# Sparsemax thresholds by a matrix of means on TensorE, in a grid of 15 steps, with scores by strips of 32 rows

**Profiler page.** The page is one execution under the profiler, slowest core; times in us unless marked ns, Lnnn a source line. Parts: engine busy times, 40 slices in busy tenths (PEclk is TensorE's granted clock), DMA queues, the critical chain, the costliest instruction groups (busy, mean ns, idle before and its releaser), DMA issues. The chain is left out here.

```text
span 3063.3 us, 53084 instructions
## 1 busy us (share of the span) xinstructions
PE 2518.6 (82%) x20664; PEld 1440.0 (47%) x20692; DVE 1995.4 (65%) x3937; ACT 1478.3 (48%) x3061; POOL 585.1 (19%) x565
## 2 busy tenths in 40 slices
PE   6888879999599889988997999879978994565654
PEld 3555546666344344444553444445654652333332
DVE  7889845555578555546764555478874236999993
ACT  6676557777332222222333444458862332455553
POOL 2343411111100033324440000011114012000000
PEclk9899989999799989998997999989987997677766
DMA  2000010000000000001000000020011111000000
GB/s 62 2 2 2 2 41 5 8 5 4 4 1 1 33 2 2 1 20 36 12 5 20 1 1 1 0 94 12 9 48 40 37 37 37 11 15 21 21 14 11
DMA packets 41995, 51.99 MB, mean 17 GB/s; under 512 B 9291, under 2 KB 30868, under 8 KB 40724
## 3 DMA queue, kind: packets, MB, share of 16 engines
q1 hardware_dynamic: 39700, 44.39, 4.6%
q0 software_dynamic: 2048, 4.20, 0.5%
HBM read 39.39 MB, written 9.18 MB: 16 GB/s over the span
## 5 line engine op out<-in xcount | busy, mean ns | idle before, releaser
L130 POOL TENSOR_TENSOR l_rstd<-l_moments,const_minus_half 128x4 f32<-128x4 f32 x88 | 97.8, 1111 | 1080.8 <-DVE l_moments L124 1075.9
L804 DVE TENSOR_REDUCE l_top<-l_ring 128x8 f32<-128x1024 f32 x128 | 150.8, 1221 | 79.5 <-PE l_ring L638 79.3
L3246 DVE SCALAR_TENSOR_TENSOR l_mix<-l_decay,l_cb 128x1024 f32<-128x1024 f32 x128 | 172.7, 1360 | 34.9 <-ACT l_decay L3124 33.9
L3124 ACT ACTIVATE l_decay<-l_p_ring 128x1024 f32<-128x1024 f32 x128 | 130.1, 1023 | 95.6 <-PE l_p_ring L2998 94.0
L350 ACT ACTIVATE l_probs<-l_probs,l_minus_top 128x128 f32<-128x128 f32 x512 | 156.8, 393 | 33.5 <-DVE l_minus_top L410 33.5
L2277 DVE TENSOR_TENSOR l_hidden<-l_act_out,l_p_spread 128x512 f32<-128x512 f32 x128 | 85.8, 684 | 103.9 <-ACT l_act_out L2113 103.4
L1209 DVE TENSOR_REDUCE l_minus_top<-l_p_score 128x4 f32<-128x1024 f32 x64 | 78.2, 1224 | 105.9 <-PE l_p_score L1037 102.2
L1939 PE MATMUL l_p_out<-l_hidden,w_wd 128*128 128x512 f32 x256 | 135.1, 610 | 13.0 <-DVE l_hidden L2277 11.8
L1921 PE MATMUL l_p_gate<-l_h_t,w_wg 128*128 128x512 f32 x256 | 136.7, 617 | 0.2 <-issue 0.2
L2113 ACT ACTIVATE l_act_out<-l_p_gate,w_eb 128x512 f32<-128x512 f32 x128 | 86.5, 686 | 104.4 <-PE l_p_gate L1921 103.9
L753 ACT ACTIVATE l_probs_t<-l_ring 128x1024 f32<-128x1024 f32 x64 | 62.0, 1022 | 149.2 <-PE l_ring L662 149.2
(11 more groups left out here) (534 smaller groups left out, 6450.4 us busy)
## 6 DMA issues: line engine op xcount, KB each, us to landing
l_c_t<-in_ctx_t SPq DMA_DIRECT2D x24, 256.0 KB, 2.8
l_rows_in<-l_zero SPq DMA_DIRECT2D x1, 2432.0 KB
l_tile_h<-l_rows_in SPq DMA_DIRECT2D x38, 64.0 KB, 1.9
l_rows_out<-l_tile_y SPq DMA_DIRECT2D x38, 64.0 KB, 1.5
w_mask<-in_mask SPq DMA_DIRECT2D x1, 2048.0 KB, 9.2
w_wg<-in_l2f_wg SPq DMA_DIRECT2D x1, 2048.0 KB
w_wu<-in_l2f_wu SPq DMA_DIRECT2D x1, 2048.0 KB
w_wd<-in_l2f_wd SPq DMA_DIRECT2D x1, 2048.0 KB
```

The lines of the kernel that those rows point to most:

```text
L130: return nc.gpsimd.tensor_tensor(rstd[:, :], moments[:, :, 1], minus_half[:, 0:moments.shape[1]], ALU.pow)
L804: nc.vector.tensor_reduce(top[:, b % 2, half * HALF:(half + 1) * HALF, 0], s, AX.X, ALU.max)\
L3124: nc.scalar.activation(decay[:, g % RING, :, :], p_ring[slot % 2][:, :, :], ACT.Exp).then_inc(evicted, 1)
L3246: nc.vector.scalar_tensor_tensor(mix[:, g % RING, :, :], decay[:, g % RING, :, :], 1.0, bcast(cb[:, i % 2, n // 4, :], [T, QH, T], 1), ALU ...
```

**Starting point.**

| what | us |
|---|---|
| median of 3 runs | 3069.98 |
| lowest and highest | 3069.30 and 3070.27 |
| profiled execution, own time | 3065.05 |
| profiled execution, span | 3063.3 |
| TensorE busy | 2518.6 (82%) |
| VectorE busy | 1995.4 (65%) |
| ScalarE busy | 1478.3 (48%) |
| GpSimd busy | 585.1 (19%) |

**Reference program.**

```python
def sparsemax(z):
    S = z.shape[-1]                                   # 32
    z_sorted = -jnp.sort(-z, axis=-1)
    cum = jnp.cumsum(z_sorted, axis=-1)
    k = jnp.arange(1, S + 1, dtype=z.dtype)
    support = 1.0 + k * z_sorted > cum
    k_sup = jnp.sum(support, axis=-1, keepdims=True)
    cum_sel = jnp.take_along_axis(cum, k_sup - 1, axis=-1)
    tau = (cum_sel - 1.0) / k_sup.astype(z.dtype)
    return jnp.maximum(z - tau, 0.0)
...
scores = jnp.einsum('blhe,bshe->bhls', queries, keys)
A = sparsemax(scale * scores)
out = jnp.einsum('bhls,bshd->blhd', A, values)
...
x = x + _L3_attn_ref(_layernorm(x, axis=-1), ...)     # sparsemax attention
x = x + _L3_xattn_ref(_layernorm(x, axis=-1), ...)    # cross attention with a dropout mask
x = x + _L3_ffn_ref(_layernorm(x, axis=-1), ...)      # quantized product
```

**Change tried.** The running sum, the multiplication and their two grid steps go. Instead the sorted rows of a block are transposed on TensorE (four transposes of 128 x 128 into one bank), ScalarE copies them to memory and subtracts 1 from the first rank of every row on the way, and TensorE multiplies them with a block matrix `mean_of` (1/r where the row's rank is at most r, in the same block of 32), so that every rank's candidate for tau stands in PSUM. VectorE then takes the maximum there, block by block, in steps that also hold the next group's sort. The two banks `p_hq` and `p_quant` are shared with the queries and the quantized product. A group now starts every 15 steps; the sort rotates over three buffers, the queries are kept for three groups, and the offsets of the other work on the grid move. The scores of a block are made by 16 products over strips of 32 rows (four heads each, one bank a strip) in place of four products over 128 rows.

```diff
-        SCAN, INVERSE, TAU = SORTED, SORTED + 1, SORTED + 2
-        PERIOD = TAU + 1
-        BEFORE, BEHIND, IN_CROSS, IN_QUANT = -12, TAU + 1, TAU + 13, TAU + 25
+        PERIOD = SORTED
+        BEFORE, BEHIND, IN_CROSS, IN_QUANT = -16, SORTED + 7, SORTED + 16, SORTED + 32
...
-            return (srt[(n - 1) % 2][:, :, :] if n else z[:, :, :]), srt[n % 2][:, :, :]
+            m = SORTED * k + n
+            return (srt[(m - 1) % 3][:, :, :] if n else z[:, :, :]), srt[m % 3][:, :, :]
...
                 def turn_h(k):
                     pe.wait_ge(normed[SPARSE], k + 1)
+                    if k >= 2:
+                        pe.wait_ge(ranked_t_ready, 4 * (k - 2) + 3)
...
                     for u in range(GROUP):
-                        nc.tensor.matmul(p_s[u][:, :], q_t[:, k % 2, u * T:(u + 1) * T], keys[:, :, :], start=True, stop=True)\
-                            .then_inc(scored, 1)
+                        for b in range(4):
+                            made = nc.tensor.matmul(p_s[b][:, u * T:(u + 1) * T], q_t[strip(b), k % 3, u * T:(u + 1) * T],
+                                                    keys[strip(b), 4 * b:4 * b + 4, :], start=True, stop=True)
+                            if u == GROUP - 1:
+                                made.then_inc(scored, 1)
+
+                def turn_ranked(k, u):
+                    if u == 0:
+                        pe.wait_ge(sorted_ready, k + 1)
+                        pe.wait_ge(kept, len(KEEPS) * (k + 1))
+                    if u == 1 and k >= 3:
+                        pe.wait_ge(quant_scaled, k - 2)
+                    if u >= 2:
+                        pe.wait_ge(ranked_t_ready, 4 * k + u - 1)
+                    ranked = step_buffers(k, SORTED - 1)[1]
+                    for b in range(4):
+                        row = u * HEADS + 4 * b
+                        last = nc.tensor.transpose((p_hq, p_quant)[u % 2][:, b * T:(b + 1) * T], ranked[:, row:row + 4, :],
+                                                   const["ident"][:, :])
+                    last.then_inc(ranked_turned, 1)
+
+                def averages(k, u):
+                    pe.wait_ge(ranked_t_ready, 4 * (k + 1))
+                    if u >= 1:
+                        pe.wait_ge(reduced, 4 * k + u)
+                    for b in range(4):
+                        last = nc.tensor.matmul(p_quant[:, b * T:(b + 1) * T], ranked_t[:, u, b * T:(b + 1) * T],
+                                                w["mean_of"][:, :], start=True, stop=True)
+                    last.then_inc(averaged, 1)
...
                 def turn_quant(k):
                     pe.wait_ge(rounded, k + 1)
+                    pe.wait_ge(reduced, 4 * min(k + 3, NG))
...
                 for g in range(FIRST, END):
+                    for u in range(GROUP):
+                        if (k := group_at(g, SORTED + u // 2)) is not None:
+                            turn_ranked(k, u)
+                        if (k := group_at(g, SORTED + 2 + u)) is not None:
+                            averages(k, u)
                     if (k := group_at(g, BEHIND)) is not None:
                         turn_tau(k)
...
                     for b in range(4):
-                        if (k := group_at(g, BEHIND + 3 + b)) is not None:
+                        if (k := group_at(g, BEHIND + 3 + b // 2)) is not None:
                             weigh(k, b)
-                    if (k := group_at(g, BEHIND + 8)) is not None:
+                    if (k := group_at(g, BEHIND + 6)) is not None:
                         project(k)
-                    if (k := group_at(g, BEHIND + 10)) is not None:
+                    if (k := group_at(g, BEHIND + 7)) is not None:
                         turn_out(k)
...
-                    if (k := group_at(g, BEFORE + 5)) is not None:
-                        scores(k)
...
+                    if (k := group_at(g, BEFORE + 5)) is not None:
+                        scores(k)
...
+                def copy_ranked(k, u):
+                    act.wait_ge(ranked_turned, 4 * k + u + 1)
+                    nc.scalar.activation(ranked_t[:, u, :], (p_hq, p_quant)[u % 2][:, :], ACT.Identity, bias=w["minus_first"][:, 0:1])\
+                        .then_inc(ranked_t_ready, 1)
...
                     if m >= 1:
                         act.wait_ge(kept, len(KEEPS) * k + m)
+                    elif k >= 1:
+                        act.wait_ge(ranked_turned, 4 * k)
...
-                    nc.vector.memset(starts[:, :, :], 1.0).then_inc(kv_ready, 1)
...
+                    if n == 1 and k >= 1:
+                        dve.wait_ge(kept, len(KEEPS) * k)
+                    if n == 2 and k >= 1:
+                        dve.wait_ge(ranked_turned, 4 * k)
...
-                def scan(k):
-                    dve.wait_ge(kept, len(KEEPS) * (k + 1))
-                    order.then(nc.vector.tensor_tensor_scan(flat(sums), flat(starts[:, :, :]), flat(ranked), 0.0, ALU.mult, ALU.add))
-
-                def inverse():
-                    order.then(nc.vector.scalar_tensor_tensor(ranked, sums, 1.0, bcast(w["inv"][:, :], [T, ROWS, S], 1),
-                                                              ALU.subtract, ALU.mult))
-
-                def threshold(k):
-                    nc.vector.tensor_reduce(minus_tau[:, :, :, 0:4].rearrange("p u b i -> p (u b) i"),
-                                            ranked.rearrange("p (n i) e -> p n i e", i=4), AX.X, ALU.max, negate=True).then_inc(tau_ready, 1)
-                    dve.wait_ge(tau_ready, k + 1)
+                def threshold(k, u):
+                    dve.wait_ge(averaged, 4 * k + u + 1)
+                    nc.vector.tensor_reduce(minus_tau[:, u, :, 0:4], p_quant[:, :].rearrange("p (b i e) -> p b i e", b=4, i=4),
+                                            AX.X, ALU.max, negate=True).then_inc(reduced, 1)
...
-                    if (k := group_at(g, SCAN)) is not None:
-                        scan(k)
-                    if (k := group_at(g, INVERSE)) is not None:
-                        inverse()
-                    if (k := group_at(g, TAU)) is not None:
-                        threshold(k)
-                    if (k := group_at(g, BEHIND + 11)) is not None:
+                    for u in range(GROUP):
+                        if (k := group_at(g, SORTED + 3 + u)) is not None:
+                            threshold(k, u)
+                    if (k := group_at(g, BEHIND + 8)) is not None:
                         add_output(k)
```

More of the change, by code:

```diff
@@ L3403, in sparse_cross_quantized @@
         h_t = [L.sbuf(f"h_t{n}", [D, GROUP * T]) for n in range(2)]
-        q_t = L.sbuf("q_t", [D, 2, GROUP * T])
+        q_t = L.sbuf("q_t", [D, 3, GROUP * T])
         scaled_bq = L.sbuf("scaled_bq", [D, 1])
@@ L3412, in sparse_cross_quantized @@
         z = L.sbuf("z", [T, ROWS, S])
-        srt = [L.sbuf(f"srt{n}", [T, ROWS, S]) for n in range(2)]
-        starts = L.sbuf("starts", [T, ROWS, S])
+        srt = [L.sbuf(f"srt{n}", [T, ROWS, S]) for n in range(3)]
+        ranked_t = L.sbuf("ranked_t", [T, GROUP, GROUP * T])
         minus_tau = L.sbuf("minus_tau", [T, GROUP, 4, S])
@@ L3457, in sparse_cross_quantized @@
         z_ready = L.sem("z_ready")
-        tau_ready = L.sem("tau_ready")
+        sorted_ready = L.sem("sorted_ready")
+        ranked_turned = L.sem("ranked_turned")
+        ranked_t_ready = L.sem("ranked_t_ready")
+        averaged = L.sem("averaged")
+        reduced = L.sem("reduced")
         tau_turned = L.sem("tau_turned")
@@ L3581, in scores @@
                     for u in range(GROUP):
-                        nc.tensor.matmul(p_s[u][:, :], q_t[:, k % 2, u * T:(u + 1) * T], keys[:, :, :], start=True, stop=True)\
-                            .then_inc(scored, 1)
+                        for b in range(4):
[25 more added lines that the diff above has]
+                    last.then_inc(averaged, 1)
                 def turn_tau(k):
-                    pe.wait_ge(tau_ready, k + 1)
+                    pe.wait_ge(reduced, 4 * (k + 1))
                     for u in range(GROUP):
@@ L3592, in turned_scores @@
                     pe.wait_ge(tau_t_ready, k + 1)
-                    pe.wait_ge(z_ready, GROUP * min(k + 2, NG))
+                    pe.wait_ge(z_ready, GROUP * min(k + 3, NG))
                     for b in range(4):
-                        nc.tensor.matmul(p_s[b][:, :], keys[strip(b), 4 * b:4 * b + 4, :], q_t[strip(b), k % 2, :],
+                        nc.tensor.matmul(p_s[b][:, :], keys[strip(b), 4 * b:4 * b + 4, :], q_t[strip(b), k % 3, :],
                                          start=True, stop=False)
@@ L3755, in copy_queries, with copy_scores @@
                     act.wait_ge(proj, k + 1)
-                    nc.scalar.activation(q_t[:, k % 2, :], p_hq[:, :], ACT.Identity, bias=scaled_bq[:, 0:1], scale=scale)\
+                    nc.scalar.activation(q_t[:, k % 3, :], p_hq[:, :], ACT.Identity, bias=scaled_bq[:, 0:1], scale=scale)\
```

(46 more changed lines are left out.)

**Estimate beforehand.** VectorE was taken to bound the last stage. Seven periods losing 36 us, some 6 us back at the end and about 2 us from the start gave minus 32 us: 3038 us, 8 times in 10 between 3022 and 3055.

**Outcome.** New time over old: 0.983, so faster.

The changed kernel takes 3020.22 us (median of 4 runs, 3013.83 to 3021.23) against 3070.12 us: a ratio of 0.983 (95% interval 0.9813 to 0.9847), 50 us less.

A forecast was written before the change was run, and what follows sets the result against it.

The forecast's parts named there:

- The trade per group: Last stage, VectorE: scan, multiplication and wide maximum, 9.0 us a group, go; four maxima, 2.8 us, come; net 6.2 us.
- which engine bounds, and that TensorE has room: Settled period: VectorE bounds, busy 50.6 of 54.7 us; TensorE, given up to 13 us more, and ScalarE still have room.
- The forecast's way to a slower kernel: Chain through TensorE and ScalarE makes VectorE wait 8 us more a period; time about 3088 us; chance of slower 0.07.
- a period loses about 5.2 us: Settled period, one group's sort to the next: 6.2 us less VectorE work, less 1 us of added waiting.
- about 4 us of waits a period stay: VectorE's waits in a period were to stay about 4 us, with 1 us added for the sorted rows' transposes.
- seven lose 36 us: Eight groups give seven periods from sort to sort, each losing about 5.2 us, 36 us together.
- an end that only gets longer: Drain after the last group: nothing hides its new chain, so some 6 us of the gain go back.
- the new chain: Last group's transposes, means and maxima through TensorE, ScalarE and VectorE: 15.5 us against 9.0 before.
- returns about 2 us: Start of the last stage: no filling of the starts tile and quicker scores make it about 2 us shorter.

**Why the forecast fell short.**

**The main cause.** The kernel is 50 us faster because VectorE, which bounds the sparsemax stage, no longer makes the threshold. With only the threshold put back on VectorE, the rest of the change left in, the kernel took 3077.3 us against 3020.2: 57 us, and 7 us more than the old kernel. VectorE's busy time from the first sort to the end was 403.0 us in that kernel and 350.9 in the changed one, so 52 of the 57 us are its work. The trade per group was 9.0 us of running sum, multiplication and wide maximum for four maxima of 0.692 us, as forecast to the tenth. The old kernel with its quantized product moved seven grid steps later, and nothing else changed, took 3054.3 us; against this best order shown for the threshold on VectorE the change is worth 34 us.

**Right: which engine bounds, and that TensorE has room.** The forecast left TensorE's and ScalarE's new work off the path of a settled period (the time from one group's sort to the next, once all three layers run), save 1 us of waiting. TensorE's means and transposes were 8.9 us of its busy time a group, where up to 13 were forecast. Its recorded products in a period rose by 72 (222 to 294), and with the scores put back to four products over 128 rows, 2.5 us more TensorE time in a period, the settled period did not move (50.96 against 50.91 us). The strips were worth 4.5 us by the medians; alone in the old kernel they gave 3.3 us. The forecast's way to a slower kernel, 8 us more waiting a period, did not come (its 3088 us left out the 2 us of the shorter start; its terms give 3087).

**Wrong: "a period loses about 5.2 us".** The forecast took 6.2 us of work less 1 us of new waiting. The settled period lost 3.8 us: VectorE's busy time fell by 6.5 us (50.6 to 44.1), but its waits grew by 2.7 us, from 4.1 to 6.8. The place of the wait was wrong too. The forecast expected it at step 2 of the next group's sort (counted from 0), which must wait for the transposes of the sorted rows behind the projection. No wait stands there in any period. VectorE's operations in one settled period of the changed kernel that waited (the timeline; the number in brackets is the idle time, then its releaser):

```profile
2760.76 0.69 DVE L3972 TENSOR_REDUCE l_minus_tau<-l_p_quant 128x16 f32<-128x512 f32 x1 [1.02 <-PE l_p_quant L3614]
...
2763.80 0.69 DVE L3972 TENSOR_REDUCE l_minus_tau<-l_p_quant 128x16 f32<-128x512 f32 x1 [0.27 <-PE l_p_quant L3614]
...
2765.67 1.23 DVE L3960 TENSOR_TENSOR l_srt<-l_srt 128x1024 f32<-128x1024 f32 x1 [1.18 <-ACT l_srt L3817]
...
2769.27 0.69 DVE L3981 TENSOR_REDUCE l_minus_top<-l_p_cross 128x4 f32<-128x512 f32 x1 [0.51 <-PE l_p_cross L3666]
...
2783.92 0.69 DVE L4012 TENSOR_TENSOR l_out<-l_out,w_quant_scale 128x512 f32<-128x512 f32 x1 [1.20 <-ACT l_out L3862]
...
2789.40 0.69 DVE L3993 TENSOR_TENSOR x_res<-x_res,l_p_cross 128x512 f32<-128x512 f32 x1 [1.60 <-PE l_p_cross L3694]
```

The second and third maximum of a group wait 1.3 us for their means, which share one bank. The larger part was not made by the new threshold: with the threshold put back on VectorE and the rest of the change left in, VectorE's waits were 7.3 us a period (57.92 less 50.64), at the same other handovers:

```profile
2852.85 1.23 DVE L3913 TENSOR_TENSOR l_srt<-l_srt 128x1024 f32<-128x1024 f32 x1 [0.75 <-ACT l_srt L3774]
...
2857.82 0.69 DVE L3941 TENSOR_REDUCE l_minus_top<-l_p_cross 128x4 f32<-128x512 f32 x1 [2.62 <-PE l_p_cross L3636]
...
2872.41 0.69 DVE L3972 TENSOR_TENSOR l_out<-l_out,w_quant_scale 128x512 f32<-128x512 f32 x1 [1.23 <-ACT l_out L3819]
...
2877.88 0.69 DVE L3953 TENSOR_TENSOR x_res<-x_res,l_p_cross 128x512 f32<-128x512 f32 x1 [1.59 <-PE l_p_cross L3664]
```

So the step that failed here is "about 4 us of waits a period stay": it took the waits of the 18-step order for those of the 15-step one. The rest of the change makes a settled period 3.2 us longer (54.7 to 57.9), and the threshold's move, in that order, makes it 7.0 shorter (57.9 to 50.9).

**Wrong: "seven lose 36 us".** The forecast gave all seven periods from one sort to the next the loss of a settled one. The seven lost 43.9 us: the first three 27.6, the last four 16.3. The pipeline is still filling in the first three. Where the old kernel finished a group's threshold ahead of the next sort, in the same period, the new one makes it during the next sort, so the first period holds no threshold at all: VectorE's work in it fell by 9.0 us (40.3 to 31.3). In the third it fell by 12.6 us (50.6 to 38.0), since the quantized product of the first group, and one norm, also come a period later now. With only that product moved behind the start of the next cross attention, the old kernel's third period fell by 4.6 us. The relief itself is nearly even: against the kernel with the threshold put back, the seven periods lost 9.2, 6.6, 6.9, 6.8, 6.9, 7.0 and 7.1 us. It is the rest of the change that is uneven: against the old kernel it takes 4.9 us off the first three periods and adds 11.6 us to the last four.

**Wrong: an end that only gets longer.** The stretch from the last sort to the last threshold grew by 7.0 us, where some 6 were forecast for the new chain (its terms, 15.6 less 9.0, give 6.6). The agreement is partly luck. From the end of the last sort to the last threshold the kernel before took 11.1 us, 2.1 of them the quantized product's work, and the changed kernel 14.1 (windows: length, busy us of PE, PEld, DVE, ACT and POOL, PEclk, DMA share, GB/s):

```profile
2980.86:2991.98 11.12, 3.19 (x12) 2.50 (x12) 10.98 (x7) 2.23 (x5) 0.00 (x0) 0.50 0.06 24
```

```profile
2941.31:2955.44 14.13, 11.20 (x64) 9.74 (x64) 6.33 (x28) 6.65 (x14) 2.01 (x2) 0.76 0.00 0
```

That is 3.0 us more. The other 4.0 lie in the last sort, 45.2 us against 41.2, which now carries the maxima of the group before among its work. And the stretch behind the last threshold, which the forecast held unchanged, got 8.7 us shorter. ScalarE's norms (`l_h`) and scaled outputs (`l_out`) in that stretch of the kernel before:

```profile
3013.60 1.64 ACT L3726 ACTIVATE l_h<-x_res,l_offset,l_rstd 128x128 f32<-128x128 f32 x4
...
3024.52 1.14 ACT L3815 ACTIVATE l_out<-l_p_quant,l_scale 128x128 f32<-128x128 f32 x4 [0.70 <-PE l_p_quant L3678]
3025.54 1.65 ACT L3726 ACTIVATE l_h<-x_res,l_offset,l_rstd 128x128 f32<-128x128 f32 x4
```

and of the changed kernel:

```profile
2979.72 1.65 ACT L3765 ACTIVATE l_h<-x_res,l_offset,l_rstd 128x128 f32<-128x128 f32 x4 [4.52 <-DVE l_offset L3922]
...
2983.06 1.65 ACT L3765 ACTIVATE l_h<-x_res,l_offset,l_rstd 128x128 f32<-128x128 f32 x4
...
2994.05 1.16 ACT L3862 ACTIVATE l_out<-l_p_quant,l_scale 128x128 f32<-128x128 f32 x4
```

Before, the last cross attention's norm (3025.54) stood in ScalarE's order behind the whole quantized product of the group before, 33.6 us after the last threshold (2991.98). Now it comes ahead of that product, 24.3 us after (2955.44 to 2979.72), and the two run side by side. In the old kernel that one offset made the end 3.7 us shorter. The other 5 us lie mostly in a sparsemax part that runs in fewer steps (25.7 to 21.3 us from the last threshold to the addition of its output), which no run tested by itself.

**Too small: "returns about 2 us".** The forecast gave the shorter start, without the filling of a constant tile and with quicker scores, 2 us, from no row. From the stage's first operation to the first sort the old kernel took 21.4 us and the changed one 16.5, so it returned 4.9. The strips alone in the old kernel took 2.5 us off that stretch; with the scores put back over 128 rows in the changed kernel it was still 1.9 us shorter than in the old one.

**The sum.** Forecast: 36 less 6 plus 2, so 32 us. Traces: 43.9 less 7.0 plus 8.7 plus 4.9, so 50, as the medians show. The direction and the bounding engine were right. The time fell out of the range on the fast side because three terms were sized too small: the seven periods by 7.9 us, the end with its chain by 7.7, and the start by 2.9. The filling and the draining had been sized from a settled period. The miss would have been larger, had the last four periods not lost less than forecast (3.8 us for 5.2).

**What to carry to other kernels.**

Cost a change to a staged pipeline in three parts, the filling, the settled period and the draining, each by its own windows: here the settled periods gave 16 of 50 us. When work is taken off the engine that bounds a fixed order and the order changes with it, take the waits of the new order as a term of their own: here they took back 2.7 of the 6.5 us, and stood there with the work put back too. And before moving work between engines, try the offsets: moving one layer by seven grid steps gave the old kernel 16 us for one changed number.

**What the runs showed of the hardware.**

More work on TensorE came with a higher granted clock. From the kernel before to the changed one with its scores put back over 128 rows, TensorE's recorded products of a period rose from 222 to 270, its busy time only from 32.7 to 34.3 us, and the granted clock of a settled period from between 0.69 and 0.75 to 0.79 or 0.80. With the strips, which take work off TensorE, the changed kernel had 294 products, 31.8 us and 0.79 to 0.83. These are means between the lower level (0.5, 1.2 GHz) and the higher (1.0, 2.4 GHz). The projection of 128 products took 5.48 us in six of the eight groups before, at a mean clock of 0.69 and after 2.2 to 3.5 us in which TensorE stood idle. In the changed kernel it took 3.85 us in six of eight, at 1.0, and in the group below no idle time stands ahead of it:

```profile
2789.42 3.85 PE L3643 MATMUL l_p_s<-l_o_of,w_wo 32*128 32x128 f32 x128
```

The converse shows as well: with the strips alone in the old kernel TensorE had less to do, and the granted clock of its settled periods was 0.62 to 0.66. The clock is not what made the kernel faster: with the threshold put back on VectorE it was 0.65 to 0.71, but 6.55 of the 7.0 us that a settled period then took more were VectorE's work.

The strips paid well on TensorE itself. With the higher level granted throughout, a group's scores took 3.60 us as four products over 128 rows (the changed kernel with these put back) and 1.17 us as sixteen over strips of 32 rows, 3.1 times less:

```profile
2825.94 3.60 PE L3588 MATMUL l_p_s<-l_keys,l_q_t 128*128 128x512 f32 x8
```

```profile
2765.27 1.17 PE L3589 MATMUL l_p_s<-l_keys,l_q_t 32*128 32x128 f32 x32
```

At the start of the stage they took 6.01 us at a mean clock of 0.61 and 2.09 us at 0.50. The Trainium skill, "TensorEngine Tiling (Array Packing)", section "Theoretical Speedup", gives up to 4 times for a dimension of 32 or less; this trace lies under that bound.

On VectorE the running sum was the dear one: 4.42 us over 2048 elements, where the multiplication and the maximum over as many took 2.29 each. The Trainium skill, "VectorE: DVE Perf Modes", section "Rules for kernel authors", calls the reduction the slowest Vector operation; the trace differs, and decides.

The last stage's first operation started between 2555.8 and 2562.3 us in the six traces, though no kernel touched what lies ahead of that stage. Differences of a few microseconds are therefore better read from the stage's own first operation on.
